# A two-layer graph transformer on one core: preparation in groups of five tiles, and a feed-forward stage with products of 128 rows

## The chip, the cores and the metric

One core of one Trainium2 chip. The metric is the device time of one execution in microseconds (us). TensorE (PE) multiplies, VectorE (DVE) and ScalarE (ACT) work on tiles in on-chip memory, GpSimd (POOL) builds masks and issues gathers, SyncE (SP) issues most transfers.

## The reference

3125 nodes with 256 features, 50000 edges sorted by destination. Each of two layers adds to `x` a graph attention over the edges and a linear attention over the nodes, then a mixture of experts. Cut to what the change touches:

```
xn = layernorm(x)
# layer 0, graph part
h = xn @ Wv + bv;  q = h @ wq + bq;  k = h @ wk + bk
e = q[src] + k[dst];  c = where(e > 0, e, 0.2 * e)
out = segment_sum(h[src] * softmax_over_dst(c), dst)
...
# layer 1, feed-forward on xf = layernorm(x)
s = relu(relu(xf @ sW1 + sb1) @ sW2 + sb2) @ sW3 + sb3      # 256 -> 256 -> 128 -> 256
o_e = relu(relu(xf @ eW1 + eb1) @ eW2 + eb2) @ eW3 + eb3    # 4 experts, 256 -> 128 -> 64 -> 256
top2 = top_k(softmax(xf @ gW + gb), 2);  w = softmax(top2)
x = x + s + sum_over_top2(w * o_e)
```

## The kernel before

The nodes lie in 25 tiles of 128 rows. The stages run one after the other, each in a block of its own; a block ends when every engine has ended its part, and SP's part ends with waits for the block's last transfers. Inside a block each engine runs its own instructions in the order in which the code writes them, and semaphores tie them together.

**Preparation** (`prepare_edges`, L140 to L365). SP loads the edge lists, then all of `x` in one transfer (L266). ACT's queue loads four small weight arrays (L285 to L288: `wqk`, `WvT_bv`, `bqk` and the router's weights) that count together on `vectors_in`. DVE turns the edge lists into "which step reads which edge" (L183 to L198), widens the vectors (L204, behind the wait for `vectors_in`), takes the layer norm's statistics of all 25 tiles (L208 to L217), then makes the tables of the 420 edge steps from TensorE's products (L220 to L248: `rel` rows, `key` rows), then the product of every normed row with `uq` (L255, 25 times, column 256 of the row). ACT norms the tiles (L304). SP writes the `rel` rows and the `key` rows to HBM, waits until both have landed, and then writes the row table (`h_table`, 25 tiles in 5 transfers, L276), each part when its five tiles have their `uq` product.

**Layer 0's edge stage** (`score_mix_sum_layer0`) gathers for each of 420 steps 128 rows of `h_table` (POOL, L1660, one DMA a step, 5 steps to a group, 10 groups of buffers called lanes). DVE makes scores of 20 steps at a time (L1801), and TensorE sums the weighted rows (L2190).

**Layer 1's feed-forward** (`ffn_layer1`, L1108 to L1450) is the last block. It is software-pipelined over slots; the lists at L1238, L1317 and L1440 give each engine's order in a slot. TensorE's pieces for a tile: `transposes` (L1162), `gate` (L1170), `hidden1` (L1181, L1185), `hidden2` (L1196, L1199), `weights` (L1209), `weights_wide` (L1218), `outputs` (L1231, L1232, L1235). Slot `s` has `transposes` and `gate` for tiles 3s to 3s+2, `hidden1` for tile s-1, `hidden2` for s-2, `outputs` for s-5. Two of its products have only 5 rows on the side that is summed over: L1218 (4 experts and one shared row spread over partitions) and L1232 (the biases). ACT has the square root of the layer norm (`root`, L1259) and the exponentials of the gates (`exps` L1309, `gap_exps` L1313); they need different activation tables, and `ACT_TABLE_LOAD` stands where the table changes. DVE takes the norm in groups of 2, 3, 5, 5, 5, 5 tiles (`add_sums`, `normalise`), the gates in groups of 5 (`shift`, `choose`, `weigh`), the product of expert rows and weights (`weighted`, L1417) and the last addition (L1424).

## Time and profile before

| what | value |
|---|---|
| median of 3 runs | 2094.37 us (2093.3 to 2100.32) |
| the profiled execution, its own time | 2090.21 us |
| its span, first to last instruction | 2088.5 us |
| preparation, 0 to the first instruction of the next block | 55.22 us |
| layer 1's feed-forward, 1845.2 to the end | 243.3 us |
| PE busy / DVE / ACT / POOL | 85% / 61% / 53% / 46% |

A busy share is a mean over stages with different limits, so the two stages that change are read by themselves in the rows. Times in the rows are from the span's start. PEclk is the clock granted to TensorE: 1.00 is 2.4 GHz, 0.50 is 1.2 GHz.

### The profile page before, as it was taken

The page shows a single profiled execution, that of the slowest core. Times are in us where ns is not written, and L with a number is a line of the kernel's source. Part 1 is how long each engine was busy: PE and PEld are TensorE (multiplying, and loading weights), DVE is VectorE, ACT ScalarE, POOL GpSimd, SP SyncE. Part 2 cuts the span into 40 slices and gives each one's busy share as a digit, 9 for nine tenths or more (in the row PEclk, how much of TensorE's full clock was granted, in tenths as well). Part 3 has the DMA queues.
Part 4 walks back from the last instruction along what each step waited for, and adds up shares of the span by engine and source line. Part 5 has one row for each costly group of instructions (what it writes and reads, how often), then busy time and mean ns, then how long its engine had stood idle before and what let it go on. Part 6 is the DMA issues. An engine that isn't in the chain of part 4 may idle for free. (4 is left out here: it accounts for less than half of the span.)

```text
span 2088.5 us, 37580 instructions
## 1 busy us (share of the span) xinstructions
PE 1767.4 (85%) x9605; PEld 1433.7 (69%) x9606; DVE 1280.1 (61%) x4780; ACT 1098.9 (53%) x3122; POOL 964.9 (46%) x1083
## 2 busy tenths in 40 slices
PE   4788888787788289999999486999999999877998
PEld 3456665566565179999999365777777777657886
DVE  6568886667777811111111697999999999864211
ACT  2366667777775223333332232767777777744332
POOL 0767777766654311111110536777777777300000
PEclk8899998989989589999999798999999999979998
DMA  4645555444440655555553524554454555300000
GB/s 145 159 110 142 135 132 133 128 110 120 117 103 14 214 208 183 177 177 185 189 181 129 127 84 119 131 145 125 129 132 132 130 130 129 63 8 6 19 19 22
DMA packets 144201, 252.64 MB, mean 121 GB/s; under 512 B 36658, under 2 KB 98920, under 8 KB 143912
## 3 DMA queue, kind: packets, MB, share of 16 engines
q0 software_dynamic: 45408, 124.48, 23.1%
q1 hardware_dynamic: 89460, 118.58, 18.2%
q10 hardware_dynamic: 9172, 7.75, 1.1%
q8 instruction: 62, 1.02, 0.2%
q14 instruction: 99, 0.81, 0.1%
HBM read 229.87 MB, written 20.85 MB: 120 GB/s over the span
## 5 line engine op out<-in xcount | busy, mean ns | idle before, releaser
L1660 POOL DMA_INDIRECT re_mix_sum_xn_of_sources<-h_table,src_by_step x420 | 403.8, 961 | 207.8 <-issue 94.8
L2532 POOL DMA_INDIRECT _and_layer_el_of_sources<-el_table,src_by_step x420 | 400.4, 953 | 169.6 <-issue 94.4
L2190 PE MATMUL ps<-re_mix_sum_xn_of_sources,_mix_sum_weighted_onehot 128*128 128x257 f32 x840 | 286.7, 442 | 22.7 <-DVE edge_sums L1904 18.8
L3093 PE MATMUL ps<-_and_layer_el_of_sources,ance_and_weighted_onehot 128*128 128x257 f32 x840 | 259.7, 396 | 32.9 <-DVE xn_then_edge_sums L2890 30.9
L3059 PE MATMUL ps<-combine_and_layer_er,e_and_layer_dst_onehot_T 128*128 x840 | 258.1, 391 | 19.5 <-DMA _and_layer_el_of_sources<-el_table,src_by_step 12.9
L1019 ACT ACTIVATE experts_hidden_T<-ps,experts_g_b_b 128x128 f32<-128x128 f32 x448 | 127.6, 368 | 270.3 <-PE ps L1062 270.3
L1904 DVE TENSOR_TENSOR edge_sums<-edge_sums,ps 128x257 f32 x399 | 165.0, 414 | 110.9 <-PE ps L2190 83.0
L1062 PEld LDWEIGHTS ps<-experts_xe_T,experts_expert_w 128*128 128x128 f32 x1792 | 210.4, 193 | 5.6 <-DVE experts_xe_T L985 1.5
L1062 PE MATMUL ps<-experts_xe_T,experts_expert_w 128*128 128x128 f32 x1792 | 211.0, 276 | 2.1 <-DVE experts_xe_T L985 2.1
L1073 PE MATMUL ps<-expert_w,experts_hidden_T 128*128 x896 | 202.8, 379 | 0.8 <-DVE experts_y_rows L993 0.8
L3093 PEld LDWEIGHTS ps<-_and_layer_el_of_sources,ance_and_weighted_onehot 128*128 128x128 f32 x840 | 154.6, 194 | 68.6 <-DVE xn_then_edge_sums L2890 43.5
L3059 PEld LDWEIGHTS ps<-combine_and_layer_er,e_and_layer_dst_onehot_T 128*128 128x128 f32 x840 | 158.5, 194 | 58.4 <-issue 36.8
L1684 ACT ACTIVATE _mix_sum_weighted_onehot<-score_mix_sum_distance,weight_by_step,ore_mix_sum_minus_weight 128x128 f32<-128x128 f32 x387 | 157.8, 482 | 76.2 <-DVE weight_by_step L1874 45.3
L2190 PEld LDWEIGHTS ps<-re_mix_sum_xn_of_sources,_mix_sum_weighted_onehot 128*128 128x128 f32 x840 | 148.5, 211 | 66.4 <-DVE edge_sums L1904 47.5
L2890 DVE TENSOR_TENSOR xn_then_edge_sums<-xn_then_edge_sums,ps 128x257 f32 x399 | 165.3, 414 | 38.9 <-DVE and_layer_shifted_scores L2860 14.1
L2581 ACT ACTIVATE ance_and_weighted_onehot<-ance_and_weighted_onehot,d_layer_weights_of_chunk,e_and_layer_minus_weight 128x128 f32<-128x128 f32 x420 | 171.7, 480 | 19.8 <-issue 12.1
L1073 PEld LDWEIGHTS ps<-expert_w,experts_hidden_T 128*128 128x128 f32 x896 | 165.9, 190 | 21.4 <-issue 1.2
L2560 ACT ACTIVATE ps<-ps 128x512 f32<-128x512 f32 x210 | 121.4, 579 | 104.6 <-DVE ps L2783 92.0
L2791 DVE CUSTOM_DVE_ANT_0 ps<-ps,bine_and_layer_attn_rows 128x256 f32<-128x256 f32 x420 | 167.3, 438 | 0.7 <-ACT ps L2560 0.7
L985 DVE TENSOR_SCALAR experts_xe_T<-ps,experts_g_b_b 128x128 f32<-128x128 f32 x112 | 40.8, 405 | 198.1 <-PE ps L1053 183.9
L967 POOL COPY experts_node_idx<-node_of_slot 128x1 int32 x56 | 10.2, 181 | 285.1 <-PE ps L1053 283.0
L2568 ACT ACTIVATE ance_and_weighted_onehot<-iota_row,rel_by_step 128x128 f32<-128x128 f32 x420 | 132.7, 389 | 0.2
(458 smaller groups left out, 3114.3 us busy)
## 6 DMA issues: line engine op xcount, KB each, us to landing
experts_expert_w<-in_eW SPq DMA_DIRECT2D x56, 1024.0 KB, 5.0
score_mix_sum_rel_bcast<-rel_by_step_rows SPq DMA_DIRECT2D x84, 160.0 KB, 3.2
bine_and_layer_rel_bcast<-rel_by_step_rows SPq DMA_DIRECT2D x105, 128.0 KB, 3.1
expert_w<-in_eW SPq DMA_DIRECT2D x8, 1024.0 KB, 10.6
y_by_slot<-experts_y_rows ACTq DMA_DIRECT2D x56, 128.0 KB, 1.7
re_mix_sum_xn_of_sources<-h_table,src_by_step POOLq DMA_INDIRECT x420, 2.9
_and_layer_el_of_sources<-el_table,src_by_step POOLq DMA_INDIRECT x420, 3.1
h_table<-xn_and_x SPq DMA_DIRECT2D x5, 642.5 KB, 6.5
```

The costliest lines, as they stand in the source:

```text
L1062: ins = nc.tensor.matmul(S.ps[:, 2 + 2 * h + m // 4, (m % 4) * P:(m % 4 + 1) * P], W1[:, h, c, m * P:(m + 1) * P], xT[:, h, c, :], start=c ...
L1073: ins = nc.tensor.matmul(S.ps[:, 1, 0:D], hT[:, h, m, :], S.W2[:, bass.ds(e, 1), m, :].squeeze(1), start=m == 0, stop=m == HC - 1)
L1660: nc.gpsimd.indirect_dma_start(got[:, g % LANES, j, :], None, S.htab_dram, bass.IndirectOffsetOnAxis(ap=S.srcX[:, g * GROUP + j:g * GROUP ...
L1684: ins = a.activation(hotw[:, g % 2, j, :], far[:, g % 2, j, :], ACT.Relu, scale=minus[:, g // CHUNK % 2, k:k + 1], bias=S.weightX[:, g * G ...
L1904: ins = v.tensor_tensor(sums, sums, new, ALU.add)
L2190: mm(ps[:, sums_bank(m), 0:D + 1], hotw[:, g % 2, j, :], got[:, g % LANES, j, :], start=True, stop=True).then_inc(ph["sums_psum"], 1)
L2532: nc.gpsimd.indirect_dma_start(got[:, g % LANES, j, :], None, S.eltab_dram, bass.IndirectOffsetOnAxis(ap=S.srcX[:, g * FOUR + j:g * FOUR + ...
L2581: ins = a.activation(hotw[:, g % 2, j, :], far[:, j, :], ACT.Relu, scale=minus[:, g // CHUNK % 2, k:k + 1], bias=weight_ring[:, g // CHUNK ...
L2791: ins = v.tensor_tensor_reduce(out=z_of(g, j), in0=z_of(g, j), in1=attn[:, :], scale=1.0, scalar=0.0, op0=ALU.mult, op1=ALU.add, accum_out ...
L2890: ins = v.tensor_tensor(sums, sums, new, ALU.add)
L3059: ins = mm(z_of(g, j), hot[:, g % 2, j * P:(j + 1) * P], er[:, bass.ds(blocks_of[g][j], 1), :].squeeze(1), start=True, stop=not by_pe)
L3093: mm(ps[:, sums_bank(m), 0:D + 1], hotw[:, g % 2, j, :], got[:, g % LANES, j, :], start=True, stop=True).then_inc(ph["sums_psum"], 1)
```

## The change

**Preparation.** DVE's first work is now the widening (L204, with its wait for `vectors_in`) and then the edge lists. `x` comes in five transfers of five tiles. The statistics, the square root, the norm and the `uq` products go by groups of five tiles, written out by hand on DVE and ACT in an interleaved order, and the step tables stand behind all of them; only `src_by_step` is made ahead of the last group's `uq` products. TensorE makes the `uq` and router rows first, then the source products with a semaphore of their own, then the rest. SP writes the five parts of the row table first and the `rel` and `key` rows behind them. POOL issues the five gathers of group 0 at the end of this block, behind waits for `src_by_step` and for all five parts of the table; the gather buffers and their semaphores move to `build` for that.

**Feed-forward.** `wT`, `spread` and the biases `b3` get 128 partitions, filled with zeros by DVE, so that the two 5-row products run over 128 rows. The pipeline has two tiles a slot ahead instead of three, `hidden1` for tile s, `hidden2` for s-1, `outputs` for s-4; 30 slots instead of 31. The norm goes by groups of 1, 2, 2, ... tiles (13 groups instead of 6). In a slot with gates, ACT now has `exps` in the middle and `gap_exps` at the end, with a `root` between them.

```diff
@@ prepare_edges
+            dve.wait_ge(made, 6)
+            dve.wait_ge(ph["vectors_in"], 64)
...
+            moments(0)
+            moments(1)
+            scales(0)
+            moments(2)
+            scales(1)
+            dve.wait_ge(ph["u_kept"], 1)
+            dots(0)
+            moments(3)
+            scales(2)
+            dots(1)
+            moments(4)
+            scales(3)
+            dots(2)
+            scales(4)
+            dots(3)
+            dve.wait_ge(ph["src_psum"], 1)
+            v.tensor_copy(S.srcX[:, :], S.ps[:, 0, 0:STEPS]).then_inc(ph["src_kept"], 1)
+            dots(4)
             dve.wait_ge(got, 1)
-            own(v.tensor_copy(S.srcX[:, :], S.ps[:, 0, 0:STEPS]))
...
+            pool.wait_ge(ph["src_kept"], 1)
+            pool.wait_ge(ph["table_out"], 16 * T5)
+            for early in range(S.gathered_early):
+                for j in range(GROUP):
+                    nc.gpsimd.indirect_dma_start(S.got[:, early, j, :], None, S.htab_dram, ...
@@ ffn_layer1
-    OUT, DEEP, PER, BANKS = 5, 4, 3, 2
+    OUT, DEEP, BANKS = 4, 4, 2
-        wT = ph.sb("weights_T", [E1 + 1, 2, P])
-        spread = ph.sb("expert_of_partition", [E1 + 1, 2, 2, EH2])
+        wT = ph.sb("weights_T", [P, 2, P])
+        spread = ph.sb("expert_of_partition", [P, 2, 2, EH2])
-        norms = [range(0, 2), range(2, 5)] + [tiles_of(k) for k in range(1, T5)]
+        norms = [range(0, 1)] + [range(t, t + 2) for t in range(1, NODE_TILES, 2)]
+        gates_at = lambda s: [k for k in range(T5) if (RING * k + RING - 2) // 2 + 1 == s]
@@ tensor engine, one slot
-                a = ahead(s)
-                transposes(a[0])
-                transposes(a[1])
-                hidden2(tile(s - 2))
-                gate(a[0])
-                transposes(a[2])
-                weights(tile(s - OUT + 1))
-                hidden1(tile(s - 1))
-                gate(a[1])
-                outputs(tile(s - OUT))
-                gate(a[2])
+                x = ahead(s)
+                transposes(x[0])
+                hidden2(tile(s - 1))
+                weights(tile(s - OUT + 1))
+                hidden1(tile(s))
+                if s == 0:
+                    gate(0)
+                transposes(x[1])
+                gate(x[0])
+                outputs(tile(s - OUT))
+                gate(x[1])
                 weights_wide(tile(s - OUT + 1))
@@ scalar engine, one slot
+                for k in gates_at(s):
+                    exps(k)
+                copy_x(x[1])
+                keep_logits(x[0])
+                keep_logits(x[1])
+                if norm(s + 3) is not None:
+                    root(s + 3)
+                for k in gates_at(s):
                     gap_exps(k)
@@ vector engine, one slot
+                for k in gates_at(s):
                     shift(k)
+                if norm(s + 2) is not None:
+                    normalise(s + 2)
+                if norm(s + 3) is not None:
+                    add_sums(s + 3)
+                for k in gates_at(s):
                     choose(k)
-                for k in gates_at(s, 2):
+                for k in gates_at(s):
                     weigh(k)
                 outputs(tile(s - OUT))
                 weighted(tile(s - OUT + 1))
```

DVE in the preparation, before, behind the edge lists' first half (`128x128` and so on are the shapes written; L208 to L217 are the statistics and scales of all tiles):

```order
L193 TENSOR_SCALAR prepare_edges_reached<-prepare_edges_step_row,prepare_edges_first_step 98x420 x4
L196 SCALAR_TENSOR_TENSOR prepare_edges_pick<-prepare_edges_step_row,prepare_edges_first_step,prepare_edges_reached 98x420 x4
L204 TENSOR_SCALAR prepare_edges_wq_wk_bv_wide<-ones,prepare_edges_wq_wk_cols 128x128 x4
L204 TENSOR_SCALAR prepare_edges_wq_wk_bv_wide<-ones,prepare_edges_wvT_and_bv 128x128 x2
L208 BN_STATS prepare_edges_ln_stats<-x 128x6 x25
L211 BN_AGGR prepare_edges_ln_mean_var<-prepare_edges_ln_stats 128x2 x25
L213 TENSOR_SCALAR prepare_edges_ln_rstd<-prepare_edges_ln_mean_var 128x25
L215 RECIPROCAL prepare_edges_ln_rstd<-prepare_edges_ln_rstd 128x25
L217 SCALAR_TENSOR_TENSOR prepare_edges_ln_shift<-prepare_edges_ln_mean_var,prepare_edges_ln_rstd 128x25
```

And with the change, from the end of the edge lists (L214 to L225 are the same statistics and scales, five tiles at a time):

```order
L206 SCALAR_TENSOR_TENSOR prepare_edges_pick<-prepare_edges_step_row,prepare_edges_first_step,prepare_edges_reached 98x420 x4
L214 BN_STATS prepare_edges_ln_stats<-x 128x6 x5
L217 BN_AGGR prepare_edges_ln_mean_var<-prepare_edges_ln_stats 128x2 x5
L219 TENSOR_SCALAR prepare_edges_ln_rstd<-prepare_edges_ln_mean_var 128x5
L214 BN_STATS prepare_edges_ln_stats<-x 128x6 x5
...
L223 RECIPROCAL prepare_edges_ln_rstd<-prepare_edges_ln_rstd 128x5
L225 SCALAR_TENSOR_TENSOR prepare_edges_ln_shift<-prepare_edges_ln_mean_var,prepare_edges_ln_rstd 128x5
L214 BN_STATS prepare_edges_ln_stats<-x 128x6 x5
```

The statistics no longer stand as one block of 25 tiles; the first scales (L223) stand behind two groups of five.

SP in the preparation, before:

```order
L265 DMA pare_edges_dst_before_tile_i<-in_dst_before 98x4
L266 DMA x<-in_x 128x25x256
L268 DMA rel_by_step_rows<-prepare_edges_rel_rows_bf 84x5x128
L271 DMA keys<-prepare_edges_key_rows_sb 84x5x128
L276 DMA h_table<-xn_and_x 128x5x257 x5
L96 UNCONDITIONAL_BRANCH
```

And with the change:

```order
L291 DMA pare_edges_dst_before_tile_i<-in_dst_before 98x4
L293 DMA x<-in_x 128x5x256 x5
L297 DMA h_table<-xn_and_x 128x5x257 x5
L300 DMA rel_by_step_rows<-prepare_edges_rel_rows_bf 84x5x128
L303 DMA keys<-prepare_edges_key_rows_sb 84x5x128
L97 UNCONDITIONAL_BRANCH
```

The row table is ahead of the `rel` and `key` rows, and `x` is in five pieces.

ACT in the feed-forward, the slot of the third group of gates, before (L1259 is the root, L1309 and L1313 the exponentials, L1265 the copy of a transposed tile, L1289 to L1303 the activations of the hidden rows):

```order
L1289 ACTIVATE ffn_layer_shared_h_T<-ps,heads_then_weights 128x128 x2
L1291 ACTIVATE ffn_layer_expert_h_T<-ps,heads_then_weights 128x128 x4
L1280 ACTIVATE ffn_layer_logits<-ps 128x4 x2
L1259 ACT_TABLE_LOAD
L1259 ACTIVATE ffn_layer_ln_rstd<-ffn_layer_ln_rstd 128x5
L1309 ACT_TABLE_LOAD
L1309 ACTIVATE ffn_layer_logits<-ffn_layer_logits 128x20
L1313 ACTIVATE fn_layer_first_second_weight<-fn_layer_first_second_weight 128x5
L1265 ACTIVATE ffn_layer_xf_T<-ps 128x256 x2
L1301 ACTIVATE ffn_layer_shared_h_T<-ps,heads_then_weights 128x128
L1303 ACTIVATE ffn_layer_expert_h_T<-ps,heads_then_weights 128x128 x2
```

And with the change, in the slot of the second group of gates (L1309 is now the root, L1361 and L1365 the exponentials, L1315 the copy of a transposed tile, L1341 and L1343 the first hidden rows):

```order
L1341 ACTIVATE ffn_layer_shared_h_T<-ps,heads_then_weights 128x128 x2
L1343 ACTIVATE ffn_layer_expert_h_T<-ps,heads_then_weights 128x128 x4
L1361 ACT_TABLE_LOAD
L1361 ACTIVATE ffn_layer_logits<-ffn_layer_logits 128x20
L1315 ACTIVATE ffn_layer_xf_T<-ps 128x256
L1332 ACTIVATE ffn_layer_logits<-ps 128x4 x2
L1309 ACT_TABLE_LOAD
L1309 ACTIVATE ffn_layer_ln_rstd<-ffn_layer_ln_rstd 128x2
L1365 ACT_TABLE_LOAD
L1365 ACTIVATE fn_layer_first_second_weight<-fn_layer_first_second_weight 128x5
L1315 ACTIVATE ffn_layer_xf_T<-ps 128x256
```

A slot with gates has three table loads where the one before had two at most, and the copy of the slot's second tile stands behind the first of them.

## Rows read from the trace of the kernel before

**Rows 1.** Windows: feed-forward start, steady part (length, PE PEld DVE ACT POOL busy, PEclk, DMA)

```profile
1851.00:1953.00 102.00, 82.82 (x544) 73.93 (x545) 48.28 (x255) 43.26 (x157) 0.00 (x0) 0.86 0.02 6
1960.00:2059.00 99.00, 99.00 (x688) 82.35 (x687) 11.84 (x28) 37.40 (x140) 0.00 (x0) 1.00 0.06 19
```

**Rows 2.** Timeline, preparation: start and length in us, engine, line, tiles, count

```profile
5.83 0.43 DVE L183 CAST prepare_edges_src_rows<-prepare_edges_src_rows_i 98x512 f32<-98x512 int32 x1 [5.72 <-DMA _edges_dst_before_tile_i<-in_dst_before]
...
8.70 2.36 DVE L196 SCALAR_TENSOR_TENSOR prepare_edges_pick<-prepare_edges_step_row,prepare_edges_first_step,prepare_edges_reached 98x420 f32<-98x420 f32 x4
11.09 0.87 DVE L204 TENSOR_SCALAR pare_edges_wq_wk_bv_wide<-ones,prepare_edges_wq_wk_cols 128x128 f32<-128x128 f32 x4
...
17.96 8.26 DVE L208 BATCH_NORM_STATS2 prepare_edges_ln_stats<-x 128x6 f32<-128x256 f32 x25 [5.60 <-DMA x<-in_x]
...
30.00 0.58 DVE L221 SCALAR_TENSOR_TENSOR pare_edges_block_of_step<-prepare_edges_step_row,ps 128x420 f32<-128x420 f32 x1
...
38.31 0.32 SPq L271 DMA_DIRECT2D keys<-repare_edges_key_rows_sb  x1
40.97 6.34 SPq L276 DMA_DIRECT2D h_table<-xn_and_x  x5
55.22 0.37 SPq L1614 DMA_DIRECT2D score_mix_sum_w_qkv<-in_WqkvT  x1
...
46.95 0.36 SPq L276 DMA_DIRECT2D h_table<-xn_and_x  x1
```

**Rows 3.** Transfers: ACT queue in 9.0 to 10.2 us, landing times of L276

```profile
q10 hardware_dynamic: 95, 0.04, 11.0%
...
DMA to landing us min/median/max: 4.0/6.5/8.1
```

**Rows 4.** Timeline of the gathers and of the first scores that read them

```profile
55.98 1.29 POOL L1660 DMA_INDIRECT re_mix_sum_xn_of_sources<-h_table,src_by_step  x1 [52.19 <-POOLq L96]
...
81.06 1.06 POOL L1660 DMA_INDIRECT re_mix_sum_xn_of_sources<-h_table,src_by_step  x1 [0.30 <-issue]
...
104.03 0.19 DVE L1801 TENSOR_TENSOR score_by_step<-score_mix_sum_k_of_chunk,re_mix_sum_xn_of_sources 128x20 f32<-128x20 f32 x1
```

**Rows 5.** Timeline of one feed-forward slot late in the kernel, TensorE only

```profile
1998.39 0.60 PE L1231 MATMUL ps<-shared_w,ffn_layer_shared_h_T 128*128 128x256 f32 x2
...
1998.91 0.69 PE L1232 MATMUL ps<-output_biases,ffn_layer_weights_T 5*128 5x256 f32 x2
...
1999.54 1.13 PE L1235 MATMUL ps<-expert_w,ffn_layer_weighted_h_T 128*128 128x256 f32 x4
...
2000.60 0.71 PE L1218 MATMUL ps<-ffn_layer_weights_T,ayer_expert_of_partition 5*128 5x128 f32 x4
...
2001.23 0.71 PE L1196 MATMUL ps<-ffn_layer_shared_h_T,heads_then_weights 128*128 128x128 f32 x4
...
2005.47 0.60 PE L1231 MATMUL ps<-shared_w,ffn_layer_shared_h_T 128*128 128x256 f32 x2
```

**Rows 6.** Timeline, feed-forward: start, table loads, a stall, tile 24, last sum

```profile
1851.34 1.11 PE L1162 MATMUL ps<-ident,xn_and_x 128*128 128x128 f32 x4 [7.83 <-DVE xn_and_x L1359]
...
1860.40 1.91 PE L1181 MATMUL ps<-ffn_layer_xf_T,heads_then_weights 128*128 128x128 f32 x8
...
1908.15 1.28 ACT L1259 ACT_TABLE_LOAD   x1
...
1909.67 1.28 ACT L1309 ACT_TABLE_LOAD   x1
...
1914.27 1.01 PE L1170 MATMUL ps<-heads_then_weights,ffn_layer_xf_T 128*128 128x4 f32 x4 [3.78 <-ACT ffn_layer_xf_T L1265]
...
2059.43 1.06 PE L1181 MATMUL ps<-ffn_layer_xf_T,heads_then_weights 128*128 128x128 f32 x8
...
2083.54 0.42 DVE L1424 TENSOR_TENSOR x<-ps,x 128x256 f32<-128x256 f32 x1 [3.88 <-PE ps L1235]
```

**Rows 7.** Clock by stretch around that stall (us, busy by engine, PEclk)

```profile
1914.00:1916.00 2.00, 1.38 (x6) 1.21 (x6) 1.79 (x14) 1.43 (x6) 0.00 (x0) 0.50 0.00 0
```

More of the change, by code:

```diff
@@ L175, in prepare_edges @@
             "edge_loads", "pool_made", "dve_own", "pe_done", "rows_out", "ends_out", "zero_out"))
+        FIVE = 5
+        fives = [range(k * FIVE, (k + 1) * FIVE) for k in range(T5)]
+        ends = lambda k: slice(k * FIVE, (k + 1) * FIVE)
         block = ph.block()
@@ L1315, in _ @@
             root(0)
-            root(1)
+            copy_x(0)
+            for n in (1, 2):
+                root(n)
             for s in range(SLOTS_):
@@ L1654, in _ @@
         def _(pool):
-            for g in range(GROUPS):
+            for g in range(S.gathered_early, GROUPS):
                 for j in range(GROUP):
```

177 lines of the change are left out of this document (98 added, 79 removed).

## The prediction

> **What bounds the kernel now.** I read the preparation and the feed-forward apart, since the diff touches no instruction between them except the five first gathers.
>
> In the preparation the timeline shows one chain on DVE and one transfer behind it [rows 2]. The edge lists take DVE from 5.83 to 11.06 us (8.70 and 2.36), 5.23 us. Widening is 1.27 us from 11.09. The statistics wait 5.60 us for `x`, which is one transfer and lands at 17.96; their 25 tiles take 8.26 us, to 26.22. Aggregation and scales fill 3.78 us up to 30.00, the step tables 8.3 us up to the key transfer's issue at 38.31, and the 25 `uq` products of L255 then take 8.65 us, up to the last issue of the row table at 46.95. The next block begins at 55.22: 8.27 us for the landing of the last part. So DVE's sum of work sets the end, with a landing behind it.
>
> In the feed-forward the windows show two regimes [rows 1]. From 1960 to 2059 PE is busy 99.00 of 99 us at full clock: TensorE bounds alone. From 1851 to 1953 it is busy 82.82 of 102 us with a mean clock of 0.86, and it waits for what DVE and ACT prepare. A stall of 3.78 us before L1170 [rows 6] is the type: it ends on ACT's copy `xf_T`, behind two table loads, 1908.15 and 1909.67. In the 2 us after it the granted clock is 0.50, that is 1.2 GHz [rows 7], so a stall is paid twice.
>
> **The preparation's change.** DVE's list now starts with the widening, behind `vectors_in`. Before, that wait was already over at 11.09, and the weights' queue still moved 95 packets between 9.0 and 10.2 us [rows 3]. I take 10.7 for its end (bounds 5.83, as if the weights were there when the edge lists are, and 11.09). What is queued behind this wait on DVE is everything: the lists too. Widening ends at 12.0 and the edge lists at 17.2; `x`'s first pieces are then in, so the 5.60 us of waiting for `x` is filled with the lists. Behind them the same work is done in fives: moments and scales (8.26 + 3.78) / 5 = 2.4 a group, for which I take 2.7 because the small instructions on 25 columns become five sets; `uq` products 8.65 / 5 = 1.73; the source copy .5. Sum: 17.2 + 5 x 2.7 + 5 x 1.73 + .5 = 39.9, so the last part of the table is issued at about 40.0 where it was 46.95. TensorE's `uq` rows and ACT's norms lie beside this work; if ACT's norm of the last group is late, each .5 us of it moves the end by as much.
>
> From there two branches run. (a) The last part lands in 4.0 us (the least of the landings [rows 3], since the four others are gone; at most 8.1), then POOL issues five gathers. The first took from 55.98 to 57.27 and the twentieth began at 81.06 [rows 4], (81.06 - 55.98) / 19 = 1.32 each, less the last one's gap: 6.4 us. 40.0 + 4.0 + 6.4 = 50.4. (b) The step tables, 8.3 us, are now last on DVE: 48.3, and the key rows' transfer behind them took 40.97 - 38.31 = 2.66 us to the next issue, which waits for it [rows 2]: 51.0. The block ends at 51.3, against 55.22: **-3.9 us**. With weights at 5.83 the lists would be through 4.9 earlier but `x` would hold the statistics up to about 1 to 3 us of that: -7. With a landing of 8.1, branch (a) gives 54.5: -0.7.
>
> The gathers' own start 5 us earlier I cost at nothing. What covers them is their lead: the first scores are at 104.03, 23 us behind the twentieth gather's start. If that lead were gone, the scores would wait for gathers and the earlier start would be a gain of up to 5 us more.
>
> **The feed-forward's change.** *Products over 128 rows.* In the late slot [rows 5] L1232, two products over 5 rows, takes 1999.54 - 1998.91 = .63 us, where L1231, two products of the same width over 128 rows, takes .52; L1218, four over 5 rows, takes .63 where L1196, four of the same width over 128, takes .55 in the same slot. Further, L1235 behind the 5-row product takes 1.06, where twice L1231's .52 would be 1.04 less the first load. I take .10 + .18 + .10 = .38 us a tile (bounds 0, and .5), which makes a slot 6.70 us instead of 7.08 (2005.47 - 1998.39). Over 25 tiles this is 9.5 us where PE bounds, and nothing in slots that wait. The zeros are written by DVE in the wait ahead of the block's first transposes (7.83 us for the norm [rows 6]), at under 1 us of DVE; half of it may show.
>
> The Trainium skill (TensorE: Matmul & The Clock Gate, LDWEIGHTS) says that a weight load over 32 rows takes the time of one over 128, since only columns count. By that rule the padding gives 0 instead of 9.5 us; the row of L1232 against L1231 speaks against it, and I go by the row.
>
> *An earlier start.* Before, the first transposes begin at 1851.34 and `hidden1` of tile 0 at 1860.40 [rows 6]. Now the norm's first group is one tile, which saves about half of a group of two (1.5 us), and `hidden1(0)` comes right behind that tile's transposes (1.1) and their copy (.4 on ACT). I take 1851.5: **-8.9**.
>
> *More stalls.* What comes next is late instead. ACT has three table loads in a slot with gates, 3 x 1.28 = 3.84 us, beside its usual 37.40 / 99 x 7.08 = 2.7 us and the exponentials: with about .7 for these 7.2 us, more than the slot's 6.70. And `gap_exps` waits for DVE's `choose`, with the slot's further ACT work behind it: the root's product, the next tile's copy and so PE's transposes and gate. Where two loads met in one slot before, PE lost 3.78 us [rows 6]. With five groups of gates this is 5 x 3.78 = 18.9. The first three slots wait for a norm each (about 6.9 together, by a walk through DVE's and ACT's lists with their durations), small waits are 1.2, and slot 0 at half clock loses 2.6. Thirteen slots hold 91.0 us of work (the first four without outputs, the rest at 6.7 to 7). Sum 91.0 + 18.9 + 6.9 + 1.2 + 2.6 = 120.6. Then the clock: each of five or six stalls is followed, as in [rows 7], by about 3 us granted at 0.50, in which 1.5 us of work is lost: 8.7. `hidden1(13)` starts at 1851.5 + 120.6 + 8.7 = 1980.8. Before, tile 24's started at 2059.43 and slots of 7.08 led to it, so tile 13's was at 2059.43 - 11 x 7.08 = 1981.6. The lead of 8.9 has shrunk to .8.
>
> *The rest.* 11 slots at -.38 are -4.2, the drain up to the last sum (2083.54 [rows 6]) with four tiles' padded products -1.3. Sum: -.8 - 4.2 - 1.3 = **-6.3**.
>
> The Trainium skill (ScalarE: Activation LUTs, What ACT_TABLE_LOAD costs) gives 1.28 us for a load and 1.38 us of drain on top, and seven more loads would be 18.6 us of ACT instead of 9.0. The load has its 1.28 here, but between the two loads of [rows 6] (1909.43 to 1909.67) there is .24 us with an ACTIVATE in it, so no such drain; I count 1.28.
>
> **The sum.** -3.9 - 6.3 = -10.2 on the profiled execution's 2090.21 (span 2088.5): 2080.0. The median of the runs is 2094.37, 4.2 above the profiled one; so the forecast for the median is 2084.
>
> **The rivals.** *A, one of the parts gives nothing.* If 5-row products cost what 128-row ones do, 9.5 us of gain goes: 2093.5. What speaks for it is that L1232's extra .11 may be the pass from one row count to another; against it that four L1218 products also show .08 more. If late weights or the gathers hold the block's end, 3.9 goes: 2088. *B, slower: the clock.* PE is at 1.2 GHz through most of slots 1 to 8 because a stall comes in every one of them. Those slots hold some 55 us of work; if 40 us more of work there and behind ran at the low level than the 17 counted, 20 more is lost and the kernel takes 2104. It decides from the point where over 20 us of work beyond mine run at 0.50, half of which, 10 us, eats the gain; from 33 us the kernel is measurably slower. For it: mean clock 0.86 in a stretch with fewer table loads [rows 1]. Against it: the clock was at full level in most of that stretch in spite of 19.2 us of idling. *C, everything gains.* The stalls hide in DVE's and ACT's slack (DVE is busy 48.28 of 102 us, ACT 43.26 [rows 1]), the clock loses nothing beyond before: -6.3 - 8.7 = -15 for the feed-forward, -6 for the preparation: 2073.5.
>
> **How the numbers follow.** Forecast .48, C .24, A .20 (half of it within the bound), B .08. One measurement of this kernel tells about 0.3% or 6.3 us from no change, so faster means below 2088.1, slower above 2100.7. The forecast's own range is 2078 to 2090 (preparation -.7 to -7, stalls one more or one less). Faster: .40 of the forecast, all of C, the .09 of A's second case: .73. Same: .08 of the forecast, .11 of A's first case, .01 of B: .20. Slower: the rest of B, .07. The range of 8 in 10 reaches down into C and up to A's first case: 2071 to 2095.
>
> **What would show it.** Step by step in the changed profile: the lists ending at 17.2 us and the table's last issue at 40.0; the next block's start at 51.3, with step tables or gathers as the last releaser; `hidden1(0)` at 1851.5 less the preparation's gain; L1232 at .52 and L1218 at .45 to .55 in a late slot of 6.7 us; loads of 1.28 with nothing behind them; PE's waits in each slot behind a gate group, near 3.8 us, on `xf_T`. The prediction is wrong if PEclk in the first ten slots lies much above or below 0.86, if the gate groups stall PE less than 2 us each, or if the late slot is not shorter than 7.0.

## The result and the profile after

The changed kernel takes **2072.45 us** (median of 4 runs, 2071.36 to 2074.23) against 2093.84 us before: a ratio of 0.9903, interval 0.9881 to 0.9924. That is 21 us faster where 10 were forecast. The time is inside the stated range, near its lower end, but the gain is twice the one that was worked out. Its profile has a span of 2070.2 us, 18.3 us less than before. The span splits like this; "feed-forward" begins at DVE's first instruction of it (`inv_softmax_sum`), and the numbers in brackets are from that start.

| us | before | changed | difference | forecast |
|---|---|---|---|---|
| first instruction of layer 0's edge stage | 55.2 | 53.1 | -2.1 | -3.9 |
| start of the feed-forward | 1845.2 | 1844.4 | -0.8 | -3.9 |
| `hidden1(0)` | (15.2) | (6.3) | -8.9 | -8.9 |
| `hidden1(13)` | (136.3) | (134.7) | -1.6 | -0.8 |
| from there to `hidden1(24)` | 77.9 | 69.4 | -8.5 | -4.2 |
| from there to the end | 29.1 | 21.7 | -7.4 | -1.3 |

The preparation first, from the timeline of the changed kernel (start, length, engine, line), DVE:

```profile
9.01 0.88 DVE L190 TENSOR_SCALAR pare_edges_wq_wk_bv_wide<-ones,prepare_edges_wq_wk_cols 128x128 f32<-128x128 f32 x4 [8.90 <-DMA prepare_edges_w_router<-in_Wr]
...
13.07 2.36 DVE L206 SCALAR_TENSOR_TENSOR prepare_edges_pick<-prepare_edges_step_row,prepare_edges_first_step,prepare_edges_reached 98x420 f32<-98x420 f32 x4
...
38.30 0.59 DVE L255 SCALAR_TENSOR_TENSOR pare_edges_block_of_step<-prepare_edges_step_row,ps 128x420 f32<-128x420 f32 x1
```

SP, and POOL with the five early gathers (L378):

```profile
25.33 13.44 SPq L297 DMA_DIRECT2D h_table<-xn_and_x  x5
...
46.65 0.33 SPq L303 DMA_DIRECT2D keys<-repare_edges_key_rows_sb  x1
53.08 0.39 SPq L1675 DMA_DIRECT2D score_mix_sum_w_qkv<-in_WqkvT  x1
```

```profile
43.80 1.40 POOL L378 DMA_INDIRECT xn_of_sources<-h_table,src_by_step  x1 [40.01 <-issue]
...
49.73 0.94 POOL L378 DMA_INDIRECT xn_of_sources<-h_table,src_by_step  x1 [0.30 <-issue]
```

These answer to [rows 2] and the first of [rows 4]. The weights were there at 9.0 us, not 10.7, so the lists end at 15.4 and the last `uq` product at 38.4 (forecast 40.0). The step tables follow and the key rows are issued at 46.65. The block still ends only at 53.08, 2.4 us behind the end of the last gather's issue, 49.73 + .94.

A late feed-forward slot, TensorE alone, which answers to [rows 5] (L1280, L1281, L1284, L1267, L1245 were L1231, L1232, L1235, L1218, L1196):

```profile
1998.13 1.06 PE L1230 MATMUL ps<-ffn_layer_xf_T,heads_then_weights 128*128 128x128 f32 x8
...
2000.81 0.60 PE L1280 MATMUL ps<-shared_w,ffn_layer_shared_h_T 128*128 128x256 f32 x2
2001.24 0.59 PE L1281 MATMUL ps<-output_biases,ffn_layer_weights_T 128*128 128x256 f32 x2
2001.67 1.03 PE L1284 MATMUL ps<-expert_w,ffn_layer_weighted_h_T 128*128 128x256 f32 x4
2002.54 0.61 PE L1267 MATMUL ps<-ffn_layer_weights_T,ayer_expert_of_partition 128*128 128x128 f32 x4
2002.98 0.61 PE L1245 MATMUL ps<-ffn_layer_shared_h_T,heads_then_weights 128*128 128x128 f32 x4
2003.43 1.06 PE L1248 MATMUL ps<-ffn_layer_expert_h_T,heads_then_weights 128*128 128x128 f32 x8
...
2004.43 1.06 PE L1230 MATMUL ps<-ffn_layer_xf_T,heads_then_weights 128*128 128x128 f32 x8
```

Before, the product behind L1196 began here:

```profile
2001.78 1.06 PE L1199 MATMUL ps<-ffn_layer_expert_h_T,heads_then_weights 128*128 128x128 f32 x8
```

The slot is now 2004.43 - 1998.13 = 6.30 us, not 6.70. From each start to the next: L1280 .43 (before .52), L1281 .43 (.63), L1284 .87 (1.06), L1267 .44 (.63), L1245 .45 (.55). The five differences are .09, .20, .19, .19 and .10, together .77, which is the slot's .78 within rounding. Two of the five are the padded products; the other three are their unchanged neighbours.

TensorE's weight loads show the same thing. Every matmul has a weight load of its own, with rows of their own (PEld). Before (start, length, and the idle time ahead of the load):

```profile
1998.28 0.30 PEld L1231 LDWEIGHTS ps<-shared_w,ffn_layer_shared_h_T 128*128 128x128 f32 x2
1998.91 0.29 PEld L1232 LDWEIGHTS ps<-output_biases,ffn_layer_weights_T 5*128 5x128 f32 x2 [0.33 <-issue]
1999.54 0.73 PEld L1235 LDWEIGHTS ps<-expert_w,ffn_layer_weighted_h_T 128*128 128x128 f32 x4 [0.33 <-issue]
2000.60 0.52 PEld L1218 LDWEIGHTS ps<-ffn_layer_weights_T,ayer_expert_of_partition 5*128 5x128 f32 x4 [0.33 <-issue]
```

And in the changed kernel:

```profile
2001.03 0.41 PEld L1281 LDWEIGHTS ps<-output_biases,ffn_layer_weights_T 128*128 128x128 f32 x2
2001.46 0.84 PEld L1284 LDWEIGHTS ps<-expert_w,ffn_layer_weighted_h_T 128*128 128x128 f32 x4
2002.32 0.63 PEld L1267 LDWEIGHTS ps<-ffn_layer_weights_T,ayer_expert_of_partition 128*128 128x128 f32 x4
```

Before, the loads at a change between 5 and 128 rows begin with their own matmul (1998.91 in both views). Those of L1232, L1235 and L1218 stand behind .33 us of idling that is put down to "issue"; at the fourth change, to L1196, the load begins at 2001.23, also with its matmul. The loads themselves are as long over 5 rows as over 128, .29 and .30 us for two. Now the load for L1281 begins at 2001.03, .21 us ahead of its matmul, and no idle time is left.

A slot with gates, which answers to the 3.78 us stall in [rows 6]. ACT, DVE and PE of the changed kernel:

```profile
1929.02 1.28 ACT L1309 ACT_TABLE_LOAD   x1
...
1930.53 1.28 ACT L1365 ACT_TABLE_LOAD   x1
1931.83 0.21 ACT L1365 ACTIVATE ayer_first_second_weight<-ayer_first_second_weight 128x5 f32<-128x5 f32 x1
```

```profile
1932.07 0.17 DVE L1453 TENSOR_SCALAR ayer_first_second_weight<-ayer_first_second_weight 128x5 f32<-128x5 f32 x1 [1.70 <-ACT ayer_first_second_weight L1365]
```

```profile
1933.92 0.37 PE L1258 MATMUL ps<-ident,expert_weights 128*5 128x128 f32 x1 [3.02 <-DVE ffn_layer_weighted_h_T L1472]
```

Read backwards: TensorE waits 3.02 us for DVE's weighted rows; DVE's `weigh` had waited 1.70 us for the gap's exponential (L1365); and that stands behind two table loads on ACT, 1929.02 for the root and 1930.53 for the exponential. The loads take 1.28 us with nothing behind them. The longest stalls behind a group of gates are 3.0 us. The clock around this one (window, busy PE, PEld, DVE, ACT, POOL, then PEclk):

```profile
1930.00:1933.00 3.00, 0.90 (x9) 0.70 (x7) 1.13 (x8) 2.96 (x8) 0.00 (x0) 0.99 0.00 0
1933.00:1936.00 3.00, 2.08 (x10) 2.00 (x11) 2.93 (x10) 0.34 (x2) 0.00 (x0) 0.50 0.13 44
1936.00:1939.00 3.00, 3.00 (x16) 3.00 (x16) 0.62 (x4) 0.00 (x0) 0.00 (x0) 0.50 0.00 0
```

TensorE was busy .90 us of the 3 with the stall, and the 6 us behind it ran at 0.50. Not every stall was followed by that: from 1976 to 1978 us TensorE was busy .46 of 2 us, and from 1978 to 1980 the granted clock was 1.00.

### The profile page after: what moved, and what is told of

Read it like the earlier page. It is cut to its first block and busy times, and to the rows that moved or that the text cites. A ratio compares the mean times of both kernels' runs of the same rounds, so it can differ in the third digit from the quotient of the medians.

```text
span 2070.2 us, 37638 instructions
## 1 busy us (share of the span) xinstructions
PE 1740.8 (84%) x9605; PEld 1434.1 (69%) x9606; DVE 1287.5 (62%) x4809; ACT 1113.4 (54%) x3142; POOL 966.7 (47%) x1083
## 5 line engine op out<-in xcount | busy, mean ns | idle before, releaser
L1721 POOL DMA_INDIRECT xn_of_sources<-h_table,src_by_step x415 | 399.7, 963 | 160.9 <-issue 93.6
L2251 PE MATMUL ps<-xn_of_sources,_mix_sum_weighted_onehot 128*128 128x257 f32 x840 | 279.5, 431 | 25.1 <-DVE edge_sums L1965 20.6
L3120 PE MATMUL ps<-combine_and_layer_er,e_and_layer_dst_onehot_T 128*128 x840 | 259.3, 393 | 21.7 <-DMA _and_layer_el_of_sources<-el_table,src_by_step 17.6
L2251 PEld LDWEIGHTS ps<-xn_of_sources,_mix_sum_weighted_onehot 128*128 128x128 f32 x840 | 143.6, 205 | 69.4 <-DVE edge_sums L1965 49.3
L2642 ACT ACTIVATE ance_and_weighted_onehot<-ance_and_weighted_onehot,d_layer_weights_of_chunk,e_and_layer_minus_weight 128x128 f32<-128x128 f32 x420 | 171.8, 480 | 20.3 <-issue 12.3
L1015 POOL COPY experts_node_idx<-node_of_slot 128x1 int32 x56 | 10.2, 182 | 285.7 <-PE ps L1101 283.6
```

The costliest lines, as they stand in the source:

```text
L1721: nc.gpsimd.indirect_dma_start(got[:, g % LANES, j, :], None, S.htab_dram, bass.IndirectOffsetOnAxis(ap=S.srcX[:, g * GROUP + j:g * GROUP ...
L2251: mm(ps[:, sums_bank(m), 0:D + 1], hotw[:, g % 2, j, :], got[:, g % LANES, j, :], start=True, stop=True).then_inc(ph["sums_psum"], 1)
L2642: ins = a.activation(hotw[:, g % 2, j, :], far[:, j, :], ACT.Relu, scale=minus[:, g // CHUNK % 2, k:k + 1], bias=weight_ring[:, g // CHUNK ...
L3120: ins = mm(z_of(g, j), hot[:, g % 2, j * P:(j + 1) * P], er[:, bass.ds(blocks_of[g][j], 1), :].squeeze(1), start=True, stop=not by_pe)
```

## The experiments

Each ratio is that to runs of the kernel before on the same chip, with its 95% interval; e5 and e6 have one run each and no ratio. The experiments ran on four chips. "Feed-forward" is its length in the profiled execution, from its first DVE instruction to the span's end: 243.3 us before, 225.8 changed.

| run | time | ratio | feed-forward | late slot |
|---|---|---|---|---|
| e1 padding only | 2070.6 | 0.9887 (0.9864 to 0.9910) | 224.3 | 6.30 |
| e2 new feed-forward only | 2074.8 | 0.9907 (0.9879 to 0.9934) | 226.1 | 6.30 |
| e3 new preparation only | 2089.0 | 0.9972 (0.9954 to 0.9990) | 246.1 | 7.08 |
| e4 changed, 5 rows again | 2086.8 | 0.9968 (0.9947 to 0.9988) | 235.0 | 7.08 |
| e5 changed, 64 rows | 2092.8, one run | | 240.9 | 7.08 |
| e6 changed, 100 rows | 2064.7, one run | | 220.7 | 6.30 |
| e7 padding and new preparation | 2073.6 | 0.9907 (0.9890 to 0.9925) | 223.9 | 6.30 |
| e8 gates reordered | 2048.8 | 0.9784 (0.9768 to 0.9801) | 205.3 | 6.30 |
| e9 ScalarE's half of e8, with VectorE's `weigh` a slot later | 2060.3 | 0.9847 (0.9821 to 0.9873) | 213.1 | 6.31 |
| e10 VectorE's half of e8 | 2054.5 | 0.9827 (0.9802 to 0.9853) | 210.5 | 6.30 |
| e11 changed, no early gathers | 2065.5 | 0.9886 (0.9858 to 0.9914) | 220.5 | 6.30 |
| e12 e8 and copy first | 2048.3 | 0.9779 (0.9757 to 0.9801) | 202.5 | 6.30 |
| e13 changed, again | 2066.7 | 0.9870 (0.9836 to 0.9904) | 220.8 | 6.30 |
| e14 e12, no early gathers | 2046.8 | 0.9764 (0.9728 to 0.9800) | 201.0 | 6.30 |
| e15 e12, old preparation | 2054.9 | 0.9803 (0.9769 to 0.9837) | 202.7 | 6.30 |

### Which part of the change brings the time (e1 to e4, e7)

```diff
@@ e1, the kernel before
-        wT = ph.sb("weights_T", [E1 + 1, 2, P])
-        spread = ph.sb("expert_of_partition", [E1 + 1, 2, 2, EH2])
+        wT = ph.sb("weights_T", [P, 2, P])
+        spread = ph.sb("expert_of_partition", [P, 2, 2, EH2])
...
-            sp.dma_start(b3[:, :], A["b3"]).then_inc(ph["last_in"], 16)
+            sp.wait_ge(ph["padded"], 1)
+            sp.dma_start(b3[0:E1 + 1, :], A["b3"]).then_inc(ph["last_in"], 16)
...
+            own(v.memset(b3[:, :], 0.0))
+            own(v.memset(wT[:, :, :], 0.0))
+            own(v.memset(spread[:, :, :, :], 0.0))
```

> The kernel before, with only the padding: the two 5-row products of a feed-forward tile run over 128 rows, the order is the old one. Theory 1: a 5-row product costs time at both of its borders to 128-row products, and the padding alone is worth what the late slot shows, .78 us a tile (7.08 to 6.30) wherever TensorE bounds, and the drain of the last four tiles gets shorter: the late slot is 6.3 us and the kernel 13 to 18 us faster. Rival: the padding is worth the .38 us of the prediction and the rest of the late slot's gain is the new order's: slot 6.7, 6 to 8 us faster.

The padding alone has the slot of 6.30 us and takes 23.6 us off (0.0113 of 2092.5), more than the 13 to 18 expected and nothing like the rival's 6 to 8. Its feed-forward is 19.0 us shorter: 11 late slots and four in the drain at .78 are 11.7 us, the waiting part got 3.0 us shorter (`hidden1(13)` at 133.4 from the start), and the rest is the clock in the drain, below.

e2 takes the whole `ffn_layer1` and the padded `b3` of the changed kernel, e3 the old `ffn_layer1`:

> The kernel before, with the whole new feed-forward and the old preparation. Theory 1: nearly all of the gain is here, 17 to 18 us faster than before. Rival: the preparation's 2.1 us at its block's end reaches the end of the kernel and more comes in the gather stage (the profiles show the first layer's last scores 6 us earlier): only 14 to 15 us faster.

> The kernel before, with the new preparation only. Theory 1: 2 us faster, within what can be told from nothing. Rival: 5 to 6 us faster, since the layer 0 edge stage keeps and adds to the earlier start.

e2 is as fast as the changed kernel, within the intervals: the gain is in the feed-forward. Its profiled preparation ended at 55.8 us and that of e3 at 54.8. e3's time came out 5.9 us faster than before (2.1 to 9.6), which is its rival's size and more than its block shows.

```diff
@@ e4, the changed kernel
-                    ins = mm(ps[:, 5, (q + 1) * P:(q + 2) * P], spread[:, q, :, :].rearrange("e m p -> e (m p)"),
-                             wT[:, t % 2, :], start=True, stop=True)
+                    ins = mm(ps[:, 5, (q + 1) * P:(q + 2) * P], spread[0:E1 + 1, q, :, :].rearrange("e m p -> e (m p)"),
+                             wT[0:E1 + 1, t % 2, :], start=True, stop=True)
...
-                mm(o, wT[:, t % 2, :], b3[:, :], start=False, stop=False)
+                mm(o, wT[0:E1 + 1, t % 2, :], b3[0:E1 + 1, :], start=False, stop=False)
```

> The changed kernel, with its two padded products back at 5 rows (the zeros are still written). Theory 1: the late slot is 7.08 us again, the drain falls to 1.2 GHz again, and the time is 12 to 17 us above the changed kernel's, about 5 us under before. Rival: the late slot is 6.7 us, and the time 6 to 8 us above the changed kernel's.

Back at 5 rows the slot is 7.08 us again and 0.65% of time returns, about 14 us, as expected (about 20 us against the ratio of e13, the changed kernel's second measurement). Only the drain, the stretch from `hidden1(24)` to the end, did not do what was expected: it stayed at full clock. With 5 rows the new order's feed-forward is shorter (235.0 us against 243.3 and e3's 246.1), and 4.3 of the 8.3 us to the kernel before are the drain's clock; with 128 rows its gain cannot be told from nothing (e1's 224.3 against 225.8 here and 220.8 in e13). e7, the old order with padding and the new preparation, says the same from the other side:

> The new preparation and the padding, with the feed-forward in its old order (three tiles ahead, six groups of the norm). Theory 1: padding alone was .9887 of before, the preparation alone .9972, so together .986, 2063 to 2068 us and faster than the changed kernel by 1 to 5 us; feed-forward 224 us long. Rival: the new order is worth its 8.9 us of earlier start here too, and this kernel is 4 us or more slower than the changed one.

Its ratio, 0.9907, is that of the changed kernel; the gain over it that theory 1 wanted did not come, nor did the rival's loss. Nor is it faster than e1 (0.9887), from which it differs by the new preparation.

### What the 5 rows cost (e5, e6)

In e5 and e6 the slices of e4 are `[0:64]` and `[0:100]`.

> The changed kernel, with the two padded products over 64 rows instead of 128. Theory A, a border price: a product over fewer rows than its neighbours pays the same at its borders whatever their number, so the late slot is 7.08 us as with 5 rows. Rival: the price falls with the rows, and the slot is about 6.7 us. Second rival: any product above a small size is free of it, slot 6.30.

> The changed kernel, with the two padded products over 100 rows. The Trainium skill (TensorE: Matmul & The Clock Gate, the part on row groups) describes the array in row groups of 32; 100 rows touch all four of them. If what counts is which groups a product touches, the late slot is 6.30 us as with 128. Rival: only equal row counts go without the price, slot 7.08 us.

The weight loads of e5:

```profile
2005.74 0.29 PEld L1281 LDWEIGHTS ps<-output_biases,ffn_layer_weights_T 64*128 64x128 f32 x2 [0.33 <-issue]
2006.37 0.73 PEld L1284 LDWEIGHTS ps<-expert_w,ffn_layer_weighted_h_T 128*128 128x128 f32 x4 [0.33 <-issue]
```

And the matmuls of e6:

```profile
1999.79 0.60 PE L1280 MATMUL ps<-shared_w,ffn_layer_shared_h_T 128*128 128x256 f32 x2
2000.23 0.60 PE L1281 MATMUL ps<-output_biases,ffn_layer_weights_T 100*128 100x256 f32 x2
2000.66 1.03 PE L1284 MATMUL ps<-expert_w,ffn_layer_weighted_h_T 128*128 128x256 f32 x4
2001.53 0.61 PE L1267 MATMUL ps<-ffn_layer_weights_T,ayer_expert_of_partition 100*128 100x128 f32 x4
```

64 rows pay what 5 rows pay: the same .33 us ahead of the load where the row count changes, and the slot at 7.08 us. 100 rows pay nothing, with starts .44, .43, .87 apart and a slot of 6.30. So the price does not shrink step by step as rows are added, nor does every unequal row count bring it: it is gone somewhere between 64 and 100 rows. That would fit the Trainium skill's description (TensorE: Matmul & The Clock Gate, Architectural detail) of an array made of 32 by 32 pieces, of which 100 rows touch all four strips and 64 rows two. But 64 and 100 rows alone do not show that the pieces touched are what counts; a limit anywhere between 64 and 100 rows would do the same, and no row count between was tried. The Trainium skill also says (TensorE: Matmul & The Clock Gate, The mechanism) that a weight load overlaps with running matmuls only when the row groups differ; the loads here are the other way round: over 128 rows in every product they run ahead (2001.03 us for the matmul at 2001.24), and at a change from or to 5 or 64 rows they do not. For these products the measurement decides.

### What stalls the first half of the feed-forward (e8 to e10, e12)

```diff
@@ e8, the changed kernel, ScalarE in a slot
+                if s == 2:
+                    exps(0)
+                for k in gates_at(s - 1):
+                    if k:
+                        gap_exps(k)
                 copy_x(x[1])
                 keep_logits(x[0])
                 keep_logits(x[1])
+                if s == 2:
+                    gap_exps(0)
                 if norm(s + 3) is not None:
                     root(s + 3)
                 for k in gates_at(s):
-                    gap_exps(k)
+                    if k:
+                        exps(k)
@@ VectorE in a slot
-                for k in gates_at(s):
-                    choose(k)
-                for k in gates_at(s):
-                    weigh(k)
+                if s == 2:
+                    choose(0)
+                    weigh(0)
                 outputs(tile(s - OUT))
                 weighted(tile(s - OUT + 1))
+                for k in gates_at(s):
+                    if k:
+                        choose(k)
+                for k in gates_at(s - 1):
+                    if k:
+                        weigh(k)
```

> The changed kernel, with the gates' work moved in the slots: for every group but the first, the exponentials stand behind the root and the gap's exponential in the next slot, so that a group of gates costs two table loads instead of three and ACT never waits there for the choice; on DVE the last addition and the weighting of tiles stand ahead of the choice and the weights of the gates. Theory 1: the stalls of about 3 us behind each group of gates are ACT's loads and DVE's chain, so 5 to 12 us come off, clock included. Rival: the stalls only move to the norms of the next tiles, since DVE and ACT have the same sum of work in these slots: less than 3 us.

> The changed kernel, with ScalarE's half of the reordering only: for all groups but the first the exponentials behind the root, the gap's exponential in the next slot (two table loads a group), and on VectorE only the weights of the gates moved to the next slot behind the choice, still ahead of the last addition and the weighting. Theory 1 (the table loads are the stall): most of the 20 us of the reordered kernel's feed-forward, length 205 to 211 us. Rival (VectorE's chain ahead of the weighting is the stall): half or less, 215 to 225 us.

> The changed kernel, with VectorE's half only: last addition and weighting ahead of the choice and the weights of the gates; ScalarE keeps three table loads and its wait for the gap. Theory 1: TensorE's waits for the weighting go, those for the copies xf_T behind the loads stay or grow, length 216 to 226 us. Rival: most of the gain is here, 205 to 211 us.

e8 gained more than its own theory: 205.3 us of feed-forward against 220.5 to 226.1 for the same products in the changed order. Its slots from `hidden1(5)` on:

```profile
1904.03 1.06 PE L1230 MATMUL ps<-ffn_layer_xf_T,heads_then_weights 128*128 128x128 f32 x8
...
1911.66 1.06 PE L1230 MATMUL ps<-ffn_layer_xf_T,heads_then_weights 128*128 128x128 f32 x8
```

They are 7.63 us apart with no wait in them, that is 6.30 and the transposes and gates of two tiles. Both halves count: e9 has 213.1 us, between its two expectations, and e10 210.5, in the range of its rival. Against the mean of the five executions with the changed order (222.8) that is -9.7 and -12.3, together more than e8's -17.5, but the five executions of that mean themselves lie 5.6 us apart. TensorE's waits tell the halves apart better. In the changed kernel it waits 9.8 us for DVE's weighted rows and 9.4 us for ACT's copies `xf_T` (the list stands in the part on the prediction). In e9, then in e10 (releaser, us in total, times, longest):

```profile
PE ps L1258 <- DVE ffn_layer_weighted_h_T L1478: 9.0, 3, 3.0
PE ps L1219 <- ACT ffn_layer_xf_T L1315: 5.9, 3, 3.0
```

```profile
PE ps L1219 <- ACT ffn_layer_xf_T L1315: 9.4, 6, 3.0
```

ScalarE's order takes 3.5 us off the waits for the copies and leaves those for the weighted rows. VectorE's order removes the waits for the weighted rows altogether and leaves those for the copies. e8 has 5.9 us for the copies and none for the weighted rows. So there were two kinds of stall, and neither the loads nor DVE's chain alone was the cause.

```diff
@@ e12, the kernel of e8, ScalarE in a slot
+                if 1 <= s < 5:
+                    copy_x(x[1])
                 relu1(tile(s))
...
-                copy_x(x[1])
+                if not 1 <= s < 5:
+                    copy_x(x[1])
```

> The kernel with the reordered gates, and in slots 1 to 4 also the copy of the slot's second tile ahead of the six relu of the first hidden rows on ScalarE. Theory 1: TensorE's waits of 1.5, 3.0 and 1.5 us for xf_T in these slots go for the most part, 3 to 6 us come off, clock included. Rival: the relu come .8 us later in each slot and the next tile's second hidden rows wait for them: no change.

The feed-forward is another 2.8 us shorter in the profile, but the times (2048.8 and 2048.3) do not tell the two apart.

### The early gathers, and what of the preparation arrives (e11, e13 to e15)

> The changed kernel, without the five early gathers: all 84 groups are gathered in layer 0's edge stage. Theory 1: the gathers' packets share the queues with the key rows, whose landing ends the preparation's block at 53.1 us; without them it ends 2 to 4 us earlier, at 49 to 51 us, and the first scores are no later, so the kernel is the same within the noise of 4 us. Rival: the block's end is set by the step tables and the key rows alone, and stays at 53 us.

SP in e11, which has `gathered_early = 0`:

```profile
47.02 0.33 SPq L303 DMA_DIRECT2D keys<-repare_edges_key_rows_sb  x1
50.14 0.39 SPq L1675 DMA_DIRECT2D score_mix_sum_w_qkv<-in_WqkvT  x1
```

The block ends at 50.14 us, 3.1 us behind the key rows' issue; with the gathers it ended 6.4 us behind it. In the changed kernel the key rows' packets (q1) were through by 50 us, and from 50 to 53 us only the gathers' (q0) moved:

```profile
q0 software_dynamic: 76, 0.23, 40.8%
q1 hardware_dynamic: 434, 0.22, 23.9%
```

```profile
q0 software_dynamic: 116, 0.30, 40.9%
```

The first two lines are 47 to 50 us (packets, MB, share), the third 50 to 53 us. So the block ends when the early gathers have landed, and issuing them there holds its end up by 3 us. e11's expectation had the size right, but not the way: the gathers do not delay the key rows, they land behind them. Nobody needs them so early. The first scores, in the changed kernel and in e11:

```profile
103.41 0.20 DVE L1862 TENSOR_TENSOR score_by_step<-score_mix_sum_k_of_chunk,xn_of_sources 128x20 f32<-128x20 f32 x1
```

```profile
101.08 0.19 DVE L1862 TENSOR_TENSOR score_by_step<-score_mix_sum_k_of_chunk,xn_of_sources 128x20 f32<-128x20 f32 x1
```

Without the early gathers they come 2.3 us earlier, not later. At the feed-forward's start nothing of it is left to see (1844.1 us in e11, 1844.4 in the changed kernel), and e11's time, 0.9886 of before, cannot be told from the changed kernel's.

> The changed kernel once more, unchanged. If the length of its feed-forward belongs to the program, it is 225.8 us again; if it belongs to the execution, anything between 220 and 226 us. The time should be .990 of before.

> The kernel that copies first, without the five early gathers. Theory 1: the preparation's block ends at 50 us instead of 53.6, nothing later needs the gathers, and the kernel is 2 to 4 us faster than the one that copies first: 2042 to 2047 us, .976 of before. Rival: the 3.4 us are lost again in layer 0's edge stage, whose first groups then have to be gathered: same as the one that copies first.

> The feed-forward of the kernel that copies first, with the old preparation. Theory 1: its block ends at 55.2 us, 1 to 2 us behind the one with the new preparation and early gathers, 5 behind the one without them; the kernel is 5 us slower than e14. Rival: nothing of the preparation reaches the end, and all three kernels are within 2 us.

The blocks end at 53.6 (e12), 49.9 (e14) and 55.7 us (e15). The times are 2048.3, 2046.8 and 2054.9: e14 and e15 differ by 8 us where 5.8 are at the block's end, and their intervals overlap a little. e3 and e15 speak for a gain of the preparation that reaches the end of the kernel; e2 beside the changed kernel and e1 beside e7 show none. That it reaches the end is likely, but neither shown nor sized. e14's ratio, 0.9764, cannot be told from e12's 0.9779, so its theory 1 is not shown either. e14 is the fastest kernel of the study, 2.4% under before and 1.0% under the changed one on the same chip (e13's 2066.7 us).

e13 answers the other question. The same program had a feed-forward of 225.8 us in one execution and 220.8 in another. Up to `hidden1(13)` the second is 6.6 us shorter, and it loses 1.6 us of that in the next slot. The windows of that stretch in the changed kernel and in e13:

```profile
1844.44:1979.15 134.71, 106.03 (x742) 101.17 (x742) 62.91 (x303) 67.23 (x214) 0.00 (x0) 0.87 0.04 12
```

```profile
1843.99:1972.08 128.09, 100.48 (x741) 95.46 (x742) 62.90 (x303) 67.38 (x214) 0.00 (x0) 0.92 0.04 12
```

The instructions are the same, and so are DVE's and ACT's busy times within .15 us; TensorE stands idle 28.7 and 27.6 us but is busy 106.0 and 100.5, at a granted clock of 0.87 in one and 0.92 in the other. e11 and e6 had 220.5 and 220.7, e2 226.1. Whether the chip has a part in it is open, since e13 may have run on another chip than the first execution. The change's gain, too, was 27 us in e13's runs (0.9870) where it was 21 us in the first (0.9903); the intervals overlap.

## Why the prediction was off

**The term that failed is the padding's price.** It was taken as .10 + .18 + .10 = .38 us a tile, from L1232 (.63) against L1231 (.52), L1218 (.63) against L1196 (.55) and L1235 against twice L1231. The rows themselves give only .11, .08 and .02; no row carries the .18 and the last .10. What failed is the comparison: the rows taken as free of the price were the neighbours of the 5-row products, and they carry a part of it. Without a change of row count L1231 is .43, L1196 .45, and L1235 falls by .19. The true price is .78, which e1, e4, e5 and e6 show in both directions. On 11 slots this is 8.5 us instead of 4.2, and on the drain's four tiles 3.1 instead of 1.3. The upper bound of .5 was too low by the same mistake.

**The drain's clock was not in the sum.** The windows from `hidden1(24)` to the end, of the kernel before, of the changed one and of e14:

```profile
2059.43:2088.50 29.07, 22.86 (x97) 14.62 (x95) 3.80 (x9) 4.22 (x16) 0.00 (x0) 0.75 0.06 20
```

```profile
2048.55:2070.20 21.65, 15.45 (x97) 13.62 (x95) 3.81 (x9) 4.21 (x16) 0.00 (x0) 0.98 0.09 28
```

```profile
2025.10:2046.80 21.70, 15.47 (x97) 13.64 (x95) 3.81 (x9) 4.21 (x16) 0.00 (x0) 1.00 0.08 28
```

Before, the clock fell in the drain: from 2077 to 2083 us it was 0.50. This accounts for the remaining 4.3 us of the -7.4, since e4 has the 5-row products and a drain of 24.8 us at 0.98. Among the profiled executions the fall came in the two that have short products in the old order, before and e3 (29.1 and 29.0 us, both at 0.75). It came neither in the two with short products in the new order (e4 and e5, 24.8 and 24.7 us) nor in any of the 13 with 100 or 128 rows (21.6 to 21.7 us), e1 and e7 in the old order among them. So it goes with the two together, as far as two executions can show it; why the clock falls there stays open.

**The preparation** came as -2.1 instead of -3.9. Branch (b), the key rows, was right (e11 ends at 50.1). Branch (a) was counted only to the end of the last gather's issue, and its landing was put at nothing; 50.4 and the 2.4 us until it landed would have given 52.8. The weights came 1.7 us before the value taken, and the sum of DVE's work behind them was right within .3 us (23.0 from the lists' end to the last product, forecast 22.7).

**The earlier start** was right: 8.9 us. **The stalls** were right in sum by luck: 128.4 us from `hidden1(0)` to `hidden1(13)`, forecast 129.3. TensorE's waits behind `hidden1(0)` are 23.2 us (30.3 in the list below less the 7.1 that lie ahead of it), not 27. Its busy time is 105.1 us, where 102.3 were counted (91.0 of work, 2.6 and 8.7 for the clock), though its slots are lighter than the 6.70 us taken. So the clock cost more than was counted. The 3 us at 0.50 behind a stall were longer than the 2 us that [rows 7] shows, and still too short: in the kernel before the clock stayed at 0.50 from 1914 to 1920 us, and in the changed one for the 6 us shown above. In three other executions of this order (e6, e11, e13) the stretch took 121.6 to 121.8 us. The mechanism was half of it: beside ACT's loads it is DVE's `choose` and `weigh` ahead of `weighted`, as e10 shows; the waits for `xf_T`, which the prediction named, are 9.4 us, those for the weighted rows 9.8. The waits of TensorE in the changed kernel from 1844 to 1980 us, with releaser, us in total, times and the longest:

```profile
PE ps L1258 <- DVE ffn_layer_weighted_h_T L1472: 9.8, 4, 3.0
PE ps L1219 <- ACT ffn_layer_xf_T L1315: 9.4, 6, 3.0
PE ps L1211 <- DVE xn_and_x L1414: 7.1, 2, 4.6
PE ps L1258 <- DVE expert_weights L1462: 2.4, 1, 2.4
PE ps L1211 <- ACT ffn_layer_logits L1332: 1.6, 1, 1.6
```

**The rivals.** A, that padding gains nothing, is refuted by e1. The Trainium skill's rule (TensorE: Matmul & The Clock Gate, LDWEIGHTS) that a load over 32 rows takes the time of one over 128 agrees with the loads' own .29 and .30 us; what was wrong is to take from it that padding gives 0, since what counts here is whether a load can run ahead. B did not come, but was nearer than it looks: the mean clock to `hidden1(13)` was 0.87, by an estimate from it and the 134.7 us some 35 us ran at the low level. The forecast had 17 behind the stalls and 5 in slot 0, and B needed 20 us more than that, not 13. C had the right time, 2073.5, but not its reasons: the stalls did not hide, and the preparation gave 2 us, not 6.

**The sum.** The feed-forward was forecast at -6.3 us and is 17.5 us shorter (243.3 to 225.8). Of the 11.2 us missed, 4.3 are the late slots (8.5 less 4.2), 1.8 the drain's products, 4.3 its clock, and 0.8 the stalls. The preparation missed 1.8 at its block's end, and of its 2.1 us only 0.8 is seen at the feed-forward's start. Among the executions profiled this start lies anywhere from 1842.2 to 1856.0 us with the stages between unchanged but for the first gathers: 1849.7 in the mean of four with the old preparation, 1846.6 in that of 13 with the new one. So the 1.3 us are not to be explained. The profiled execution came out 8.1 us under its forecast of 2080.0, the 11.2 less 3.1 of the forecast's 3.9 that had not arrived at the feed-forward's start. The median adds 3.7: it was put 4.2 us above the profiled time, as before, and lay only .5 above it.

## What to carry to other kernels

When a product over few rows stands among products over 128, its neighbours pay too, so price it against a stretch that has no short product at all; and look for idle time put down to "issue" ahead of weight loads. Rows of zeros can be cheaper than fewer rows. In a pipelined slot, work that is needed only later (the choice and weights of gates) goes behind what the next slot waits for, and functions that need different tables go in an order that shares a load across slots. A transfer issued "early" inside a block can hold up the block's end (3 us here), though nobody needs it yet. To tell two causes of a stall apart, compare whom the engine waits for in the runs with one half each, not only the sums.

## What the runs showed of the hardware

A product over 5 or 64 rows between products over 128 cost .78 us in a tile with two such places, by an estimate .2 us for each of the four changes of row count; over 100 rows it cost nothing (slots of 7.08 and 6.30 us). The weight loads over 5 rows took as long as those over 128 (.29 and .30 us for two), but did not begin ahead of their matmuls. One and the same program's granted clock to TensorE over the same stretch of some 130 us was 0.87 in one execution and 0.92 in another, with 6.6 us between them; so a difference of that size between two single profiles of such a stretch cannot be put down to the change.
